# Routed experts: two groups routed ahead of the products, resident down weights, blocks of 128 rows, 2 KB row pieces

### What is the reference?

```python
xn = x * rsqrt(mean(x * x, -1) + eps) * ln_w
vals, idx = top_k(xn @ Wg + bg, 2)               # 8 experts, 2 taken
topk_w = softmax(vals)
we = sum(one_hot(idx, 8) * topk_w[..., None], -2)
for e in range(8):                               # Wa, Wb: 128 x 512, W2: 512 x 128
    y = (silu(xf @ W1a[e] + b1a[e]) * (xf @ W1b[e] + b1b[e])) @ W2[e] + b2[e]
    acc = acc + we[:, e, None] * y
```

### What does the change do?

1. Groups 0 and 1 are both normed and routed before the first product; group g+2 is routed in between the steps of group g. GpSimd computes the norm powers of group g+1 in between the scatters of group g. `comb` is doubled for that.
2. The down weights of all experts (`wd`, 16 KB a partition) are loaded once per stage and stay in SBUF; `down` picks the expert by a register that TensorE loads from `map`. The weights of a step are without them.
3. `m2` and `m3` use blocks of 128 rows instead of 256, and groups of 3 and 5 batches instead of 4 and 4: 8 + 12 steps each. The ring of `m2` holds the weights of 3 steps instead of 4.
4. A partition reads and writes four consecutive rows of the list (2 KB), where it had pieces of one row (`m1`) or two; the scatter's places are permuted to match.
5. The row buffers are cleared by SyncE's queue during the feed-forward of layer 0, not at the start.
6. In `m3` VectorE evicts the down products instead of ScalarE, and the store comes a unit later; in `m1` the biases are computed a step later.

```diff
-PLANS = {"m1": Plan(32, 4, 128, False, (2, 3, 3), 6), "m2": Plan(8, 2, 256, False, (4, 4), 3), "m3": Plan(8, 2, 256, True, (4, 4), 3)}
+PLANS = {"m1": Plan(32, 4, 128, False, (2, 3, 3), 6, 4), "m2": Plan(8, 2, 128, False, (3, 5), 3, 3), "m3": Plan(8, 2, 128, True, (3, 5), 3, 4)}
...
+    wd = st.load("wd", [P, E, FC * D], 1)
...
     def at(g, tick):
-        end = last_logits(g) + 7 if g + 1 < G else 3 * pl.batches[g]
-        return pl.u0[g] + min(tick, tick * (pl.sb[g] * FC - LAG - 2) // end)
+        end = last_logits(g) + 7 if g + 2 < G else 3 * pl.batches[g]
+        return pl.u0[g] + min(tick, tick * (pl.sb[g] * FC * 2 // 3) // end)
...
-                sp.dma_start(xg[:, k % RING].rearrange("p (j t) d -> p j t d", t=TPB),
-                             xs[g][r:r + L, :].rearrange("(j p t) d -> p j t d", p=P, t=TPB)).then_inc(x_in[k % RING], 16)
+                sp.dma_start(xg[:, k % RING], xs[g][r:r + L, :].rearrange("(p t) d -> p t d", p=P)).then_inc(x_in[k % RING], 16)
...
             def down(u):
                 k, m = u // FC, u % FC
-                if m == 0 and k:
-                    pe.wait_ge(o_ready, k)
+                if m == 0:
+                    g = pl.group(k)
+                    q = (k - pl.k0[g]) * BPS
+                    pe.wait_ge(map_ready, g + 1)
+                    experts[0] = nc.values_load_multi_w_load_instructions(
+                        bmap[g][0:1, q:q + BPS], engines=(mybir.EngineType.PE,), min_val=0, max_val=E - 1)[1]
+                    if k:
+                        pe.wait_ge(o_ready, k)
                 pe.wait_ge(h_ready, u + 1)
                 for t in range(TB):
-                    n = pl.WD + m * P
                     r = pe.matmul(c.ps[Y_][:, t * P:(t + 1) * P], h[:, u % DEPTH, t * P:(t + 1) * P],
-                                  w[:, k % 4 * BPS + t // TPB, n:n + P],
+                                  wd[:, bass.ds(experts[0][t // TPB], 1), m * D:(m + 1) * D].rearrange("p o n -> p (o n)"),
                                   start=(m == 0 and t == 0), stop=(m == FC - 1), skip_group_check=True)
...
-            for b in range(pl.b0[1]):
-                if b + 1 < pl.b0[1]:
+            for b in range(pl.b0[2]):
+                if b + 1 < pl.b0[2] and b + 1 != pl.b0[1]:
                     turn(b + 1, early=True)
                 logits(b)
-            ranks(0)
+                if b + 1 == pl.b0[1]:
+                    ranks(0)
+                    turn(b + 1, early=True)
+            ranks(1)
+            st.wait_loads(pe, 1)
```

More of the change, by code:

```diff
@@ L336, in _ @@
             st.issue_loads(sp)
+            sp.wait_ge(core.lasting_sem("zeros_ready"), 1)
+            for xs, n in zip(core.xs, ROWS):
+                for r in range(0, n, P * NT):
+                    m = min(P * NT, n - r)
+                    sp.dma_start(xs[r:r + m, :].rearrange("(p t) d -> p t d", p=P),
+                                 core.xn[:, 0:m // P, :]).then_inc(core.lasting_sem("zeroed"), 16)
         @block.gpsimd
@@ L516, with __init__ @@
 class Plan:
-    def __init__(self, E, topk, blk, relu, batches, ring):
-        self.E, self.topk, self.blk, self.batches, self.ring = E, topk, blk, batches, ring
+    def __init__(self, E, topk, blk, relu, batches, ring, wring):
+        self.E, self.topk, self.blk, self.batches, self.ring, self.wring = E, topk, blk, batches, ring, wring
         self.G = len(batches)
@@ L528, in __init__ @@
         self.WD = (1 if relu else 2) * self.FC * P
-        self.BA = self.WD + self.FC * P
+        self.BA = self.WD
         self.WC = self.BA + (self.FC + 2 if relu else 2 * self.FC)
@@ L566, in stage_routed @@
     top, mark, pm = st.sb("top", [P, GT, 8]), st.sb("mark", [P, GT, 8]), st.sb("places", [P, GT, 8])
-    ex, den, comb = st.sb("ex", [P, GT, E]), st.sb("den", [P, GT, 1]), st.sb("combine", [P, GT, E])
+    ex, den, comb = st.sb("ex", [P, GT, E]), st.sb("den", [P, GT, 1]), [st.sb(f"combine{i}", [P, GT, E]) for i in range(2)]
     sel, cnt2, inc2 = st.sb("selected", [P, GT, E]), st.sb("counts", [P, E * GT]), st.sb("running", [P, E * GT])
@@ L574, in stage_routed @@
     eq, wgt = st.sb("slot_of", [P, GT, E]), [st.sb(f"weights{g}", [P, tiles[g], K]) for g in range(G)]
+    pos, pos2, pos3 = (st.sb(f"pos{i}", [P, GT, K], I32) for i in range(3))
     combT = st.sb("combineT", [E, L])
@@ L587, in stage_routed @@
     scattered = [s(f"scattered{g}") for g in range(G)]
-    w_in, x_in = [s(f"w{i}_in") for i in range(4)], [s(f"rows{i}_in") for i in range(RING)]
+    w_in, x_in = [s(f"w{i}_in") for i in range(WR)], [s(f"rows{i}_in") for i in range(RING)]
     stored = [s(f"stored{i}") for i in range(2)]
@@ L606, in last_logits @@
     def last_logits(g):
-        return max(5 + 2 * (pl.batches[g + 1] - 1), 3 * pl.batches[g])
+        return max(5 + 2 * (pl.batches[g + 2] - 1), 3 * pl.batches[g])
     def at(g, tick):
-        end = last_logits(g) + 7 if g + 1 < G else 3 * pl.batches[g]
-        return pl.u0[g] + min(tick, tick * (pl.sb[g] * FC - LAG - 2) // end)
+        end = last_logits(g) + 7 if g + 2 < G else 3 * pl.batches[g]
+        return pl.u0[g] + min(tick, tick * (pl.sb[g] * FC * 2 // 3) // end)
     def at_collect(j):
@@ L632, in weights @@
                 sp.wait_ge(map_ready, g + 1)
-                if k >= 4:
-                    sp.wait_ge(d_ps, (k - 3) * FC)
+                if k >= WR:
+                    sp.wait_ge(d_ps, (k - WR + 1) * FC)
                 e = nc.values_load_multi_w_load_instructions(bmap[g][0:1, q:q + BPS], engines=(mybir.EngineType.SP,),
@@ L637, in weights @@
                 for j in range(BPS):
-                    sp.dma_start(w[:, k % 4 * BPS + j, :],
-                                 c.A[f"{tag}_w"][bass.ds(e[j], 1), :, :].rearrange("o p n -> p (o n)")).then_inc(w_in[k % 4], 16)
+                    sp.dma_start(w[:, k % WR * BPS + j, :],
+                                 c.A[f"{tag}_w"][bass.ds(e[j], 1), :, :].rearrange("o p n -> p (o n)")).then_inc(w_in[k % WR], 16)
             def rows_in(k):
@@ L646, in rows_in @@
                     sp.wait_ge(x_ps, k - RING + 1)
-                sp.dma_start(xg[:, k % RING].rearrange("p (j t) d -> p j t d", t=TPB),
-                             xs[g][r:r + L, :].rearrange("(j p t) d -> p j t d", p=P, t=TPB)).then_inc(x_in[k % RING], 16)
-            for k in range(4):
+                sp.dma_start(xg[:, k % RING], xs[g][r:r + L, :].rearrange("(p t) d -> p t d", p=P)).then_inc(x_in[k % RING], 16)
+            for k in range(WR):
                 weights(k)
@@ L656, in _ @@
                     rows_in(k + RING)
-                if k + 4 < SB:
-                    weights(k + 4)
+                if k + WR < SB:
+                    weights(k + WR)
         @block.gpsimd
@@ L663, in _, with powers, scatter @@
             ch.reset()
-            def scatter(i):
+            def powers(i):
+                b0, b1 = pl.b0[i], pl.b0[i + 1]
+                n1[b0 % 2].pool_rstd(g, ch)
+                yield
+                for b in range(b0, b1):
+                    if i < 2 and b + 1 < b1:
+                        n1[(b + 1) % 2].pool_rstd(g, ch)
+                        yield
+                    n2[b % 2].pool_rstd(g, ch)
+                    yield
+                    if i >= 2 and b + 1 < b1:
+                        n1[(b + 1) % 2].pool_rstd(g, ch)
+                        yield
+            def scatter(i, step):
                 g.wait_ge(idx_ready, i + 1)
+                beside = powers(i + 1) if i + 1 < G else iter(())
                 for n in range(tiles[i]):
@@ L670, in scatter @@
                                              in_=y2[:, pl.b0[i] * TB + n, :], in_offset=None).then_inc(scattered[i], 16)
+                        if (n * K + k) % step == step - 1:
+                            next(beside, None)
+                for _ in beside:
+                    pass
             def gather(i, j, tile):
@@ L686, in may_gather @@
                     g.wait_ge(summed, earlier[-1] + 1)
[L688 to L702, removed]
+            for _ in powers(0):
+                pass
+            for i in range(G):
+                scatter(i, 2 if i == 0 else 6)
                 if i >= 2:
@@ L731, in _ @@
         def _(pe):
-            turned_rows, turned = [0], [0]
+            turned_rows, turned, experts = [0], [0], [None]
             def turn(b, early=False):
@@ L758, in ranks @@
                 pe.wait_ge(sel_ready, g + 1)
-                if g:
-                    pe.wait_ge(base_done, pl.b0[g])
+                if g >= 2:
+                    pe.wait_ge(base_done, pl.b0[g - 1])
                 pe.matmul(c.ps[R_][:, 0:tiles[g] * E], tri[:], sel[:, 0:tiles[g], :].rearrange("p t e -> p (t e)"), start=True, stop=True)
@@ L767, in combine_t @@
                 pe.wait_ge(comb_ready, g + 1)
-                pe.wait_ge(placed, g + 1)
+                pe.wait_ge(placed, min(g + 2, G))
                 if b:
@@ L794, in up @@
                     pe.wait_ge(xg_ready, k + 1)
```

(111 more changed lines are left out.)

33 lines of the change are left out of this document (16 added, 17 removed).

### What does the profiler show before the change?

How to read it: one execution, slowest core, us unless ns; L and a number is a source line. 1 busy time by engine, 2 the same in 40 slices (tenths; PEclk the granted TensorE clock), 3 DMA queues, 4 the chain that set the end, 5 groups by cost and what they waited for, 6 DMA issues and landing times. The chain is left out here.

```text
span 5571.6 us, 167653 instructions
## 1 busy us (share of the span) xinstructions
PE 4081.0 (73%) x67780; PEld 3250.8 (58%) x67780; DVE 2974.3 (53%) x8006; ACT 1753.9 (31%) x3729; POOL 2658.8 (48%) x3024
## 2 busy tenths in 40 slices
PE   2779864344218888898898889989896489388494
PEld 1544443344216777777777677777774379377394
DVE  4831275354365565665565566556565543388522
ACT  2632222133113333333333333333332134111052
POOL 1310012323635665666566666656663332377643
PEclk8889986677558999999999999999997789699697
DMA  3000004346300000000000000000000145100153
GB/s 126 2 22 0 2 2 127 108 137 181 93 14 12 10 12 10 12 12 10 12 10 12 13 10 12 12 10 12 10 12 7 55 137 201 38 1 1 52 187 112
DMA packets 174149, 252.43 MB, mean 45 GB/s; under 512 B 23472, under 2 KB 141376, under 8 KB 172224
## 3 DMA queue, kind: packets, MB, share of 16 engines
q1 hardware_dynamic: 113344, 167.08, 9.8%
q10 hardware_dynamic: 43776, 41.95, 2.2%
q0 software_dynamic: 16384, 33.59, 2.1%
HBM read 181.73 MB, written 60.82 MB: 44 GB/s over the span
## 5 line engine op out<-in xcount | busy, mean ns | idle before, releaser
L2555 POOL TENSOR_TENSOR e_kd<-e_kd,e_tail 128x512 f32<-128x512 f32 x325 | 368.9, 1135 | 570.1 <-PE psum L2662 557.7
L2692 PE MATMUL psum<-e_T,e_N 64*64 64x32 f32 x10400 | 407.8, 232 | 67.5 <-remote 65.0
L2692 PEld LDWEIGHTS psum<-e_T,e_N 64*64 64x64 f32 x10400 | 371.3, 148 | 111.6 <-issue 106.5
L2662 PE MATMUL psum<-e_kd,e_k 64*64 64x64 f32 x10400 | 420.1, 237 | 1.0 <-issue 0.8
L669 POOL DMA_INDIRECT rows_in<-xn,m_idx x256 | 253.2, 989 | 303.8 <-DVE m_idx L1054 227.9
L2662 PEld LDWEIGHTS psum<-e_kd,e_k 64*64 64x64 f32 x10400 | 372.5, 149 | 7.7 <-issue 1.3
L787 PE MATMUL psum<-ident,m_rows 128*128 128x128 f32 x416 | 74.3, 308 | 397.0 <-issue 236.8
L809 PE MATMUL psum<-m_rowsT,m_w 128*128 128x128 f32 (+1 forms) x1664 | 335.7, 360 | 5.7 <-DVE m_rowsT L1085 4.7
L675 POOL DMA_INDIRECT m_back<-m_rows_out,m_idx x256 | 248.3, 970 | 188.2 <-issue 124.4
L2713 PE MATMUL psum<-e_Z,e_TT 64*64 64x32 f32 x8320 | 302.1, 221 | 29.5 <-DVE e_Z L3065 22.6
L3065 DVE COPY e_Z<-psum 64x256 f32<-64x256 f32 x325 | 135.9, 418 | 314.8 <-PE psum L2692 314.8
(11 more groups left out here) (461 smaller groups left out, 10885.1 us busy)
## 6 DMA issues: line engine op xcount, KB each, us to landing
m_w<-in_m_w SPq DMA_DIRECT2D x224, 193.0 KB, 3.0
m_w<-in_m_w SPq DMA_DIRECT2D x48, 772.0 KB, 6.1
m_rows<-rows_in SPq DMA_DIRECT2D x104, 256.0 KB, 4.5
m_rows_out<-m_out ACTq DMA_DIRECT2D x104, 256.0 KB, 2.3
m_w<-in_m_w SPq DMA_DIRECT2D x48, 515.0 KB, 4.7
e_w<-in_e_w SPq DMA_DIRECT2D x66, 321.0 KB, 2.9
rows_in<-xn ACTq DMA_DIRECT2D x6, 2048.0 KB, 22.3
rows_in<-xn,m_idx POOLq DMA_INDIRECT x256, 2.2
```

Source lines behind the costliest of these rows:

```text
L2555: return g.tensor_tensor(both_odd(dst[:], m), both_odd(src[:], m), gate.unsqueeze(1).broadcast_to((P, 2, nb, m)), ALU.mult)
L2662: r = pe.matmul(c.psum[half(h), G_, chunk(u)], keys[half(h), chunk(u)], both_odd(gated[half(h), :, chunk(u)], 1 << l), start=True, stop=True)
L2692: r = pe.matmul(c.psum[half(1 - h), Z_, u * HC:(u + 1) * HC], N[half(h), l - 1, chunk(u)], even(T[half(h), chunk(u)], 1 << l), start=True, ...
```

### How long did it take before?

| | before |
|---|---|
| median of 3 runs | 5562.62 us (5561.36 to 5565.02) |
| profiled execution | 5573.47 us, span 5571.6 us, mean granted TensorE clock 0.862 |
| TensorE matmul busy | 4081.0 us, 73% |
| VectorE busy | 2974.3 us, 53% |
| ScalarE busy | 1753.9 us, 31% |
| GpSimd busy | 2658.8 us, 48% |
| HBM | 181.73 MB read, 60.82 MB written |

### What happened to the run time?

The edit saved 3.4% of the run time.

The changed kernel takes 5371.52 us (median of 4 runs, 5360.15 to 5377.83) where the kernel before took 5561.99 us beside it: a ratio of 0.9655, 95% interval 0.9638 to 0.9671, or 190.5 us less. The profiled execution has a span of 5376.0 us at a mean clock of 0.868.

What follows compares the result with a forecast made beforehand. Bounds: GpSimd's scatters between groups in the first routed stage, TensorE in the second and third, transfers at the start. Terms -130, +5, -20, -25, -50, +40, +40 sum to -140 us: about 5420 us, 8 in 10 between 5340 and 5490.

Steps and rivals of the forecast that it cites:

- The main cause: First routed stage: routing two groups ahead puts the scatters of groups 1 and 2 beside products, about -130 us.
- The longer front: First routed stage: routing group 1 ahead of the first product, beside the scatter of group 0, costs some +5 us.
- Lighter weights and larger pieces: First routed stage: a third less weight traffic and larger pieces give 0.5 us a step, -25 us over 56 steps.
- Fewer steps in the second and third stage: 24 to 20 steps each saves 50 and 35 us; narrower products take back some 35 us; so -50 us.
- the price of 130 ns for a narrow product: Second and third stage: 225 ns per 256-column product, 130 ns per 128-column one, so splitting takes back 35 ns each.
- The read of the expert numbers on TensorE: Once for each of 96 steps, taken at 0.4 us without a row to price it, +40 us.
- the forecast's way to a slower kernel: Expert-number reads and register-addressed products stall TensorE's queue over 2.5 us a step, +240 us, about 5610 us; slower: chance 0.06.
- The start: First attention's weights land late behind the clearing of the row buffers; clearing in the next stage gives about -20 us.
- Fronts and tails of the second and third stage: Eight more gathers per tail and five batches routed ahead rather than none: +10 and +10 us a stage, +40 us.

### Why was the prediction right in its outcome, and where its terms were off?

The forecast was 5420 us, 8 in 10 between 5340 and 5490, faster. Measured were 5371.5 us: 190 us less where 140 were forecast. The main cause was named rightly; most of the smaller terms were mis-sized, in both directions, and that the sum came within 50 us owes something to errors that cancelled.

**The main cause: the scatters between the groups of the first routed stage.** Before, TensorE stood still twice, for 71.1 and 71.6 us, while GpSimd scattered the 48 tiles and choices of the next group. Routing two groups ahead puts the scatters beside products. The prediction took 130 us for it, from windows of 62 and 64 us that lie inside the idle stretches, and 5 us back for a longer front. The stage's products went from 554.2 to 414.6 us; its front grew by 20 us, not 5. With only one group routed ahead in that stage and all else as changed, the idle stretches came back at 62.8 and 63.8 us, the stage took 759.1 us (754.3 before the change, 633.8 after it), and the kernel took 5487.5 us, 111 us more: more than half of the kernel's gain, and all of this stage's. Merely finishing the routing in two thirds of a group, still one group ahead, left gaps of some 40 us each, and 5458.4 us.

**The longer front was mis-sized.** The step was "it runs beside the scatter of group 0". It does, but both share GpSimd: the scatter of group 0 took 61 us instead of 42, as the norm powers of group 1 stand in the same queue and one waited 7 us for VectorE. VectorE itself routed group 1 until 884.3 us, ahead of the first step.

**Lighter weights and larger pieces: the 25 us did not come.** The prediction inferred from a DMA share of 0.63 that less traffic would speed each of the first stage's steps by 0.5 us. The run with one group routed ahead had the resident weights, the large pieces and the later biases in place, and its products still took 558.7 us against 554.2 before. With the down weights streamed again (192 instead of 159 GB/s in that stage) the kernel took 5374.4 us, and with pieces of 512 B 5362.3 us: both as the changed kernel. The Trainium skill, "DMA: Bandwidth & Descriptors", Specifications, gives 512 B as the least size of a transfer for full rate; the run with 512 B pieces lost no time, though its DMA engines were busy 0.57 of that stage's products instead of 0.53 for the same 159 GB/s. VectorE's waits for weights, 35 us in 120 before, are gone in both of these runs too, and were worth nothing: the last 20 steps of the stage took 128.0 us before and 127.9 after. What took them away, either half of the relief alone or the bias made a step later, was not tried.

**Fewer steps in the second and third stage: right in kind, too small.** The products measured 46 and 35 us less, 81 us, where 50 were forecast: four steps less at 12.4 and 8.8 us, 85 us, with 35 us back because a product of 256 columns becomes two of 128. Both prices were whole stages divided by their steps, with the waits and the work beside the steps in them. Where TensorE has nothing beside the steps, one took 10.92 and 7.46 us before, and 11.16 and 7.58 us with narrow blocks. The step that failed most was the price of 130 ns for a narrow product, 35 ns more for each wide one that is split. (The remainder of 5.2 us was also divided among 40 narrow products; the trace has 36 a step, 32 down and 4 to turn the rows. All these counts are the trace's, in which an up or down product of the kernel stands twice.) The 0.24 and 0.12 us a step are 7.5 ns for each of the 32 and 16 that are split, and take back some 7 us in all, not 35. With blocks of 256 put back the kernel took 5440.6 us, 61 us more, and the products of the two stages 34 and 28 us more; the other 12 and 7 us came with everything else as changed, in the steps between which group 1 was routed before, and the forecast had nothing for them.

**The read of the expert numbers on TensorE: 40 us were set aside, none was needed.** With the read and the register addresses gone and the weights streamed, a step of the second stage took the same 11.16 us, its products the same 248 us, and the third's 175 instead of 171. That also rules out the forecast's way to a slower kernel, a stall of 2.5 us a step. (The time given for it, 5610 us, should by the forecast's own sum be some 5620.)

**The start: 20 us forecast, 30 measured.** The forecast counted only the weights behind the clearing. The input too was held up, by 10 us. With the clearing put back at the start the first matmul came 30.0 us later, the first routed stage 31.2 us later, and the kernel took 5403.7 us, 28 to 32 us more. So where the clearing now runs it costs nothing that shows.

**Fronts and tails of the second and third stage: 40 us forecast, 33.6 measured** (3.6, 4.5, 12.5 and 13.0 us). Eight more gathers in each tail account for 8 x 1.2 us.

The parts undone one at a time give 111 + 61 + 28 = 200 us, against 190 for the whole.

### What carries over to other kernels?

When one engine prepares the next group while others work on the present one, compare the length of the preparation that can't be cut with what is left of the group once its inputs are known; if that is less, look a group further ahead instead of starting a little earlier. A busy share of the DMA of 0.6 does not show that transfers bind: find the wait on them, and see whether it comes back under more traffic. Read the length of an idle stretch from the engine's own waits, not from a window laid into it. Price an instruction or a step in a stretch where its engine never waits, and charge the work beside the steps separately.

### What did the runs show of the hardware?

- In a stage where TensorE is never idle, a step took 10.92 us with 32 products of 256 columns in it and 11.16 us with those as 64 of 128, all in float32 (7.46 and 7.58 us with 16 and 32): splitting a product cost 7.5 ns, worked out from these. (Products as the trace counts them, two for one up or down product of the kernel.) Of 128 columns they took 111 ns each (406 in 45 us, the line below).
- Loading registers from SBUF on TensorE, four values a step, and addressing its operands through them left no trace in a stage where TensorE was busy throughout: the step was 11.16 us with and without. This window of the changed kernel has it.

```profile
4385.00:4430.00 45.00, 45.00 (x406) 45.00 (x405) 18.02 (x64) 23.38 (x75) 7.68 (x9) 1.00 0.71 250
```

- An indirect scatter of 128 rows of 512 B occupied GpSimd for 0.96 us, with 0.30 us to the next, and norm powers put between such scatters on the same engine held them up: 32 of them took 61 us instead of 42.
- TensorE's granted clock stood at 0.50 or 0.51, the 1.2 GHz level, in the windows in both idle stretches of the first routed stage, where TensorE had no product, and its mean over that stage's products rose from 0.73 to 0.83 once the gaps were gone.
